# A decoder layer's attention with scores computed in both orientations, stacked operands moved by DMA, and cross-attention scores with keys in the array

**Profile.** One profiled execution on the slowest core, in us unless ns is written; L12 is line 12 of the kernel. 1 busy time (PEld: TensorE's weight loads), 2 busy tenths in 40 slices (PEclk: granted clock), 3 DMA queues, 4 the chain that ended last, 5 costly groups with the idle time before them and its releaser, 6 DMA issues.

```text
span 866.2 us, 15008 instructions
## 1 busy us (share of the span) xinstructions
PE 805.0 (93%) x4904; PEld 626.9 (72%) x4904; DVE 590.9 (68%) x896; ACT 406.9 (47%) x746; POOL 402.7 (46%) x493
## 2 busy tenths in 40 slices
PE   5899989999999989997999999999999999968995
PEld 4788857777777667675877778787787777746873
DVE  4977788888888958354575756757666675666535
ACT  2100068888888854333535454353643626434111
POOL 3521343333334244476565564745547464453502
PEclk9899979999999999998999999999999999978898
DMA  8402000000000303111011110111102002000002
GB/s 319 164 13 81 4 1 1 0 0 0 0 0 0 121 14 106 42 42 56 15 51 44 36 48 24 48 36 36 48 24 61 0 0 97 0 0 1 2 1 97
DMA packets 18438, 35.40 MB, mean 41 GB/s; under 512 B 3056, under 2 KB 3824, under 8 KB 17776
## 3 DMA queue, kind: packets, MB, share of 16 engines
q1 hardware_dynamic: 18416, 35.12, 12.3%
HBM read 33.02 MB, written 2.10 MB: 41 GB/s over the span
## 4 chain that ended last, share of the span: by engine, by line
PE 64%; DVE 16%; issue 10%; POOL 7%; ACT 2%; DMA 1%; DVEq 0%; POOLq 0%; SPq 0%; ACTq 0%
PE ps L1244 23%; PE ps L1248 13%; PE ps L1486 7%; PE ps L1368 5%; PE ps L1449 5%; DVE wxs L747 3%; PE ps L1475 3%; PE ps L1338 3%; PE ps L1341 2%; DVE vwa L1014 2%; DVE vwb L1014 2%; PE ps L1445 1%; DVE prob L988 1%; PE ps L1584 1%; POOL xres L382 1%
## 5 line engine op out<-in xcount | busy, mean ns | idle before, releaser
L1244 PE MATMUL ps<-x1T,wqs 128*128 128x512 f32 x768 | 190.1, 397 | 1.4 <-DVE x1T L938 1.4
L1244 PEld LDWEIGHTS ps<-x1T,wqs 128*128 128x128 f32 x768 | 143.8, 190 | 31.5 <-DVE x1T L938 1.6
L612 ACT ACTIVATE sq<-ps 128x512 f32<-128x512 f32 x64 | 38.2, 596 | 123.3 <-PE ps L1244 122.9
L879 DVE TENSOR_REDUCE small<-ps 128x4 f32<-128x1024 f32 x64 | 78.0, 1218 | 6.0 <-PE ps L1341 2.9
L883 DVE TENSOR_TENSOR sb<-ps,small 128x1024 f32<-128x1024 f32 x64 | 78.3, 1224 | 2.2
L521 ACT ACTIVATE sb<-sb 128x1024 f32<-128x1024 f32 x64 | 68.0, 1063 | 16.6 <-DVE sb L883 16.6
L492 ACT ACTIVATE pts<-ps 128x512 f32<-128x512 f32 x128 | 70.1, 604 | 10.8 <-PE ps L1248 10.7
L492 ACT ACTIVATE qkt<-ps 128x512 fp32r<-128x512 f32 x64 | 38.4, 601 | 73.6 <-PE ps L1248 73.6
L399 POOL TENSOR_TENSOR prob<-prob,maskx 128x512 f32<-128x512 f32 x32 | 41.9, 1311 | 60.0 <-DVE prob L988 60.0
L1248 PE MATMUL ps<-identf,sb 128*128 128x128 f32 x512 | 68.7, 277 | 1.1 <-ACT sb L521 0.7
L1449 PEld LDWEIGHTS ps<-KTx,qT 128*128 128x128 f32 x512 | 59.6, 191 | 13.2 <-issue 13.2
(11 more groups left out here) (162 smaller groups left out, 1541.0 us busy)
## 6 DMA issues: line engine op xcount, KB each, us to landing
wqraw<-in_wqT SPq DMA_DIRECT2D x32, 256.0 KB, 2.6
wxraw<-in_woT SPq DMA_DIRECT2D x32, 256.0 KB, 2.6
wraw<-in_wqkv SPq DMA_DIRECT2D x3, 1024.0 KB, 12.3
kvraw<-in_wkT SPq DMA_DIRECT2D x2, 1024.0 KB, 6.7
kvraw<-in_wvT SPq DMA_DIRECT2D x2, 1024.0 KB, 10.8
xraw<-in_xT SPq DMA_DIRECT2D x8, 256.0 KB, 2.8
xres<-in_x SPq DMA_DIRECT2D x8, 256.0 KB, 2.6
out_y<-fout SPq DMA_DIRECT2D x8, 256.0 KB, 2.0
```

The costliest lines, as they stand in the source:

```text
L879: nc.vector.tensor_reduce(top_of(c), scores_of(c), AX.X, ALU.max).then_inc(s_max, 1)
L1244: last = mm(dst, left(a, k), right(b, k), start=at_ == 0, stop=at_ == len(n) - 1)
```

**Timings so far.**

| what | number |
|---|---|
| time, median of 3 (lowest to highest) | 866.52 us (865.61 to 867.16) |
| span of the profiled execution | 866.2 us |
| TensorE, VectorE, ScalarE, GpSimd busy, whole span | 805.0, 590.9, 406.9, 402.7 us |
| the same, attention at 121 to 310 us (189 us) | 187.0, 162.8, 164.8, 68.0 us |
| the same, a loop of cross-attention at 430 to 476 us (46 us) | 44.7, 28.6, 19.6, 29.5 us |
| TensorE waits for VectorE's output sums (L1020), 400 to 820 us | 9.3 us, 9 times |

**Computes.**

```python
qkv = hidden_states @ qkv_w + qkv_b
q, k, v = jnp.split(qkv, 3, axis=-1)
...
q = _rope(q, cos, sin)
k = _rope(k, cos, sin)
scores = jnp.einsum('bqhd,bkhd->bhqk', q, k) * scale
scores = scores + (1.0 - causal) * MASK_VAL
probs = jax.nn.softmax(scores, axis=-1)
ctx = jnp.einsum('bhqk,bkhd->bqhd', probs, v).reshape(b, s, e)
return ctx @ out_w + out_b
...
q = (hidden_states @ q_proj_w.T).reshape(B, Q, NUM_HEADS, HEAD_DIM).transpose(0, 2, 1, 3)
q = rmsnorm(q, q_norm_w)
scores = jnp.einsum('bhqd,bhkd->bhqk', q, k) * scale + attention_mask
...
x = _layernorm(x + _L0_attn_ref(...), axis=-1)
x = _layernorm(x + _L0_xattn_ref(...), axis=-1)
x = _layernorm(x + _L0_ffn_ref(...), axis=-1)
```

**Patch.** Queries and keys are now transposed once per tile of 128 tokens in the projection stage, split into high and low parts, and put together by DMA from SBUF to SBUF into stacks of 53 rows (three times 16 channels, four rows for a shift, one for the mask), 24 transfers for each batch. Each quad's scores are computed with queries on the partitions for the maximum alone; the maxima are transposed (four rows) and copied by ScalarE into the shift rows, and the scores are computed again with keys on the partitions, with the shift in the contraction. The exponential reads those from PSUM and its output goes to the values product without a transpose. The last tile's rotation, transposes and split are spread over early quads. In cross-attention the keys (64 per batch) are the weights and the queries move, 256 columns in each of four matmuls; the result is copied by ScalarE and transposed back. The casts of the cross-attention output weights (`wx_high`) go from VectorE to ScalarE, as do the casts of the projection's input tiles. SBUF addresses are rearranged.

```diff
+KS = 3 * D + 5
...
+        stk = at("stk", 110, [P, 2, 2, 4, 4, SEQ], F32R)
+        cpt = at("cpt", 174, [P, 2, 4, 4, SEQ], F32R)
+        pt = at("pt", 36, [P, 2, 2, 2, 2, SEQ], F32)
...
+            def stack_rows(b, par, hp, group):
+                rows = slice(D * (2 * hp + par), D * (2 * hp + par + 1))
+                row = 64 * par + (0, D, 2 * D + 5)[group]
+                pieces = (slice(0, 4, 2), slice(0, 4, 3), slice(1, 3))[group]
+                sp.dma_start(stk[row:row + D, 1 - b % 2, :, hp, :, :].bitcast(F32).rearrange("p a c k -> p a (c k)"),
+                             cpt[rows, b % 2, pieces, :, :].bitcast(F32).rearrange("p a c k -> p a (c k)")
+                             ).then_inc(d_stk[b], 16)
...
+            sp.wait_ge(qk_hi, 4)
+            sp.wait_ge(qk_lo, 4)
+            stack_batch(0, between)
+            sp.wait_ge(qk_hi, 8)
+            sp.wait_ge(qk_lo, 8)
+            stack_batch(1)
...
+            for b in range(2, B):
+                sp.wait_ge(qk_hi, 4 * b + 4)
+                sp.wait_ge(qk_lo, 4 * b + 4)
+                sp.wait_ge(t_mm, 4 * HQ * (b - 1))
+                stack_batch(b)
...
+            def shift_out(i):
+                act.wait_ge(m_tr, i + 1)
+                for par in range(2):
+                    copy(shift_rows(i, par), ps[0:4, 6, 0:SEQ].unsqueeze(1).broadcast_to([4, 2, SEQ])
+                         ).then_inc(m_sb, 1)
+            def exps(i, u):
+                act.wait_ge(t_mm, 4 * i + u + 1)
+                if u == 0 and i >= 2:
+                    act.wait_ge(pv, i - 1)
+                nc.scalar.activation(pt[:, i % 2, u // 2, u % 2, :, :], heads(ps[:, 4 + u % 2, :], 2), ACT.Exp,
+                                     scale=0.25).then_inc(s_exp, 1)
...
+            for k in range(1, NI + 2):
+                if k <= NI:
+                    shift_out(k - 1)
+                if k >= 2:
+                    exps(k - 2, 0)
+                    exps(k - 2, 1)
+                    exps(k - 2, 2)
+                    exps(k - 2, 3)
...
-            def less_max(i, par, c):
-                dve.wait_ge(s_max, 2 * i + c + 1)
-                tt(sb[:, par, c].rearrange("p (j r) k -> p r j k", r=2), scores_of(c), over(top_of(c), SEQ),
-                   ALU.subtract).then_inc(s_free, 1)
...
+                    if n == 1 and 1 <= t < NT - 1:
+                        if t >= 2:
+                            pe.wait_ge(qk_lo, 2 * t - 2)
+                        turn_qk(t - 1, 0)
+                        turn_qk(t - 1, 1)
...
+            def natural(i, c):
+                if c == 0 and i % HQ == 0:
+                    pe.wait_ge(d_stk[i // HQ], NSTK)
+                if c == 0 and i >= NI // 2:
+                    pe.wait_ge(m_zero, 2 * (i - NI // 2) + 2)
+                if i == 0:
+                    pe.wait_ge(qkv_free, 3 * NT + (2, 4)[c])
+                else:
+                    pe.wait_ge(s_max, 2 * i + c - 1)
+                for hp in range(2):
+                    for par in range(2):
+                        mm(ps[:, 2 * c + par, hp * SEQ:(hp + 1) * SEQ], stack(i, par, 0, hp)[:, c * P:(c + 1) * P],
+                           stack(i, par, 1, hp), start=hp == 0, stop=False)
+                for par in range(2):
+                    last = mm(heads(ps[:, 2 * c + par, :], 2)[:, :, c * P:(c + 1) * P], diagb[:],
                               causb[:].unsqueeze(1).broadcast_to([P, 2, P]), start=False, stop=True)
                 last.then_inc(s_mm, 1)
-            def turn_probs_pair(i, par, half, last_two=False):
...
+            def turn_max(i):
+                pe.wait_ge(s_max, 2 * i + 2)
...
+                for c in range(2):
+                    last = turn(ps[0:4, 6, c * P:(c + 1) * P], top_of(i, c))
+                last.then_inc(m_tr, 1)
+            def turned(i, kc):
+                if kc == 0:
+                    pe.wait_ge(m_sb, 2 * i + 2)
+                if i == 0 and kc == 0:
+                    pe.wait_ge(qkv_free, 3 * NT + 6)
+                else:
+                    pe.wait_ge(s_exp, 4 * i + 2 * kc)
+                for hp in range(2):
+                    for par in range(2):
+                        mm(ps[:, 4 + par, hp * SEQ:(hp + 1) * SEQ], stack(i, par, 1, hp)[:, kc * P:(kc + 1) * P],
+                           stack(i, par, 0, hp), start=hp == 0, stop=False)
+                for par in range(2):
+                    mm(heads(ps[:, 4 + par, :], 2)[:, :, kc * P:(kc + 1) * P], causb[:],
+                       diagb[:].unsqueeze(1).broadcast_to([P, 2, P]), start=False, stop=True).then_inc(t_mm, 1)
+            def values(i):
+                pe.wait_ge(s_exp, 4 * i + 4)
...
+                for kc in range(2):
+                    for j in range(4):
+                        last = mm(ps[32 * j:32 * j + 2 * D, 7, 0:SEQ], vst[:, i % 2, kc, j, :],
+                                  pt[:, i % 2, kc, j % 2, j // 2, :], start=kc == 0, stop=kc == 1)
...
+            for k in range(NI + 2):
+                if k < NI:
+                    natural(k, 0)
+                if 1 <= k <= NI:
+                    turn_max(k - 1)
+                if k >= 2:
+                    turned(k - 2, 0)
+                if k >= 3:
+                    values(k - 3)
+                if k < NI:
+                    natural(k, 1)
...
+                if k >= 2:
+                    turned(k - 2, 1)
...
+                if k >= 3:
+                    turn_out(k - 3)
...
-                for t in range(NT):
-                    last = mm(ps[:, 2, t * XS:(t + 1) * XS], qT[:, j % 2, t * P:(t + 1) * P],
-                              KTx[:, g, t // 2 * XS:(t // 2 + 1) * XS], start=True, stop=True)
+                for pair in range(2):
+                    for d in range(2):
+                        b = 2 * pair + d
+                        last = mm(ps[XS * d:XS * (d + 1), 2, pair * SEQ:(pair + 1) * SEQ],
+                                  keyc[:, b * XS:(b + 1) * XS], qT[:, j % 2, b * SEQ:(b + 1) * SEQ],
+                                  start=True, stop=True)
                 last.then_inc(sx_mm, 1)
+            def turn_scores(g, j):
+                h = XR * g + j
...
+                pe.wait_ge(st_sb, h + 1)
+                natural_ = ps[:, 2, :].rearrange("p (a d c k) -> p a d c k", a=2, d=2, c=2)
+                for pair in range(2):
+                    for c in range(2):
+                        last = turn(natural_[:, pair, :, c, :], sT[:, pair, c * P:(c + 1) * P])
+                last.then_inc(st_tr, 1)
```

More of the change, by code:

```diff
@@ L74, in decoder_layer @@
-        orders = at("orders", c0 + 6.8125, [P, NE], F32)
-        small = at("small", c0 + 7, [P, 256], F32)
+        causb = at("causb", c0 + 1, [P, P], BF16)
+        diagb = at("diagb", c0 + 1.25, [P, P], BF16)
+        ropes = at("ropes", c0 + 1.5, [P, 2, 2, D], F32)
+        mhalf = at("mhalf", c0 + 1.75, [P, 8], F32)
+        orders = at("orders", c0 + 1.78125, [P, NE], F32)
+        wqn = at("wqn", c0 + 1.8125, [P, 1], F32)
+        wkn = at("wkn", c0 + 1.875, [P, 1], F32)
+        wqk = at("wqk", c0 + 1.9375, [P, 1], F32)
@@ L140, in decoder_layer @@
         wts = at("wts", 175, [P, 8, NT], F32)
-        d_const, d_ctx, d_wo, d_f = map(sem, ("d_const", "d_ctx", "d_wo", "d_f"))
+        d_const, d_ctx, d_wo, d_f, d_crow, d_bias = map(
+            sem, ("d_const", "d_ctx", "d_wo", "d_f", "d_crow", "d_bias"))
+        d_stk = [sem(f"d_stk{b}") for b in range(B)]
         d_out = [sem(f"d_out{n}") for n in range(2)]
@@ L187, in heads, with place, stack, shift_rows @@
             return ap.rearrange("p (a b) -> p a b", a=n)
-        def pt_bank(j):
-            return (6, 0)[j % 2]
+        def place(i):
+            return 1 - i // HQ % 2, i % HQ // 2, 2 * (i % 2)
+        def stack(i, par, a, hp):
+            slot, chunk, first = place(i)
+            return stk[64 * par:64 * par + KS, slot, a, first + hp, chunk, :]
+        def shift_rows(i, par):
+            slot, chunk, first = place(i)
+            return stk[64 * par + 2 * D:64 * par + 2 * D + 4, slot, 0, first:first + 2, chunk, :]
+        def compact(t, piece):
+            return cpt[:, t // 2 % 2, piece, :, (t % 2) * P:(t % 2 + 1) * P]
+        def turned_bank(t, a):
+            return 6 if t == NT - 1 else 6 + a
+        LAST_ROTATION = range(2, 8)
+        LAST_TURNS = (8, 9)
+        def const_of(par):
+            first = 64 * par + 2 * D
+            return slice(first, first + 5), first
+        def rotated(t):
+            return qlast if t == NT - 1 else qrot
+        def top_of(i, c):
+            return small[:, 112 + 8 * (i % 2) + 4 * c:116 + 8 * (i % 2) + 4 * c]
         def vws(b):
@@ new lines, in stack_batch, with const_rows @@
+            def stack_batch(b, third=None):
+                for n in range(6):
+                    group = n // 2
+                    for hp, par, g in ((n % 2, 0, group), (2 + n % 2, 1, (group + 1) % 3),
```

(191 more changed lines are left out.)

384 lines of the change are left out of this document (176 added, 208 removed).

**Effect.** Run time went down by 7.6%.

The changed kernel took 800.26 us (797.71 to 803.41), against 866.07 us for the kernel before in the same comparison: a ratio of 0.9241, with a 95% interval of 0.9214 to 0.9268. The profiled execution after the change spans 795.9 us, against 866.2 us; it is the fastest of the four of the changed kernel (797.71 us), so the traces differ by 70.3 us where the medians differ by 65.8 us. Between the same points of TensorE's timeline the two traces divide as follows (each duration is the difference of two start times).

What follows compares the result with a forecast made beforehand. TensorE was taken to bound attention and projections, and its work to count fully in cross-attention. From 866.5 us: 28 less in attention, 10.5 given back (projection transposes, pipeline), 13 less for cross-attention scores, 3 for casts: 833 us, range 812 to 852.

Steps and rivals of the forecast that it cites:

- TensorE sets the pace: Attention before the change: TensorE was said to bound it, one quad of heads every 6.09 us with no idle between.
- the values product's 1.55 us: Attention, per quad: the product's 1.55 us was kept within the 5.0 us left to TensorE, though it might get shorter.
- the serial exchange of scores and exponentials: Attention: with one pair of banks, each half of the turned scores waits for the previous half's exponentials; 5.2 us per quad expected.
- a deeper pipeline: Attention: filling and draining a deeper pipeline was to give back about 5 us.
- The order of the column groups: Attention, values product: it may get shorter than 1.55 us because its matmuls now alternate column groups; no size given.
- ScalarE's load before: Attention, per quad: ScalarE's work put at about 6.1 us before, falling to 3.6 us.
- Projections: Projection stage, which TensorE also bounds: 48 added transposes were to give back about 5.5 us.
- The stacking transfers: Some 3.1 MB per batch, expected to land behind the projections and behind earlier quads.
- Cross-attention scores: Cross-attention, on TensorE: the new scores with transposes were to save some 0.4 us x 32 = 13 us.
- The casts moved off VectorE: Cross-attention: VectorE loses four casts per group, which shortens a few waits for it, about 3 us.

**Why the prediction was right in direction and wrong in size.**

The forecast was 833 us, 33 us less; the kernel took 800.26 us, 65.8 us less.

**The main cause of the measured outcome is the attention: 51.6 of the 70.3 us that the profiled execution lost.** Its quad went from 6.09 to 4.50 us. Two things make this up. About 0.5 us of the old quad were not TensorE's work at all: with one wait for a copy taken away and VectorE's maximum halved, the kernel before ran its quads in 5.61 us and took 851.62 us, with all its transposes. The other 1.1 us are TensorE's own work: 24 transposes less, 2.8 us, and a second set of scores and the maxima's transposes more, 130.50 - 129.84 + 128.08 - 126.98 = 1.76 us (the rest, 0.07 us, is the values product, 1.07 us in that run and 1.00 us now). That TensorE's work counts fully after the change is shown by the run with sixteen transposes per quad put back for 20 quads: 835.41 us, 35.15 us more, where 20 x 1.75 us make 35.0.

**The step that failed: "TensorE sets the pace" before, with "no idle between", and so the values product's 1.55 us taken as its own time.** The prediction carried that 1.55 us over to 5.0 us per quad, and added 0.2 us for the serial exchange of scores and exponentials. That an engine busy nearly all of a stretch sets its pace did not hold here: TensorE was busy 187.0 of 189 us, and part of that was a wait. In fact the product is 1.0 us; 0.55 us of it was a wait of the fourth head's column group for ScalarE's last copy, unseen because the other three groups were at work in that time. With that wait alone removed from the kernel before, its product took 1.06 us and its time did not move (ratio 0.9999, 0.9976 to 1.0021): a loop through exponential, copies, transposes, scores, maximum and subtraction closed in 6.06 us as well. The change removed the copies of the probabilities and the subtraction, and with them both loops.

In microseconds, the step was wrong by 0.55 x 32 = 17.6 us for the product. Two smaller terms were wrong too: 0.2 x 32 = 6.4 us for an exchange that did not cost anything (ScalarE waits for TensorE about 1 us per quad, not the other way round), and 5 us for a deeper pipeline. The last did not appear in the profiled execution: beyond 32 quads the stage had 207.2 - 32 x 6.09 = 12.3 us before and 155.65 - 32 x 4.50 = 11.7 us after. These are 29.0 us, against the 28.6 us between the 23 us that the prediction had net for this stage and the 51.6 us measured.

Part of that last term is the clock and not the pipeline. In the kernel before, TensorE's granted clock was 0.50 (its level of 1.2 GHz) from 113 to 122 us, as the attention began; it fell during a wait of 2.00 us for GpSimd, 1.6 us of work behind one of 0.94 us for ScalarE. In the changed kernel's profiled execution it was 1.00 (2.4 GHz) up to the end of the stage. In the run that changes only the casts in cross-attention the attention is the changed kernel's, and there the clock was 0.50 from 120 to 124 us, behind waits of 0.59 and 0.30 us for VectorE that the changed kernel's execution has too: its second values product began 18.2 us after the first scores instead of 16.2. With such a fall in both kernels the stage would have lost some 2 us less, an estimate from these traces, and as much of the 5 us for the pipeline would have shown.

The Trainium skill, Perfetto Trace Analysis, section Identifying the Most-Contended Engine, says that the busy share of matmuls is not a good measure of how close a kernel is to its roofline, because pipelined instructions look smaller in the trace, and names the share of peak flops and the busy share of weight loads instead. This trace agrees that the matmul share misleads, but the other way round: 187.0 busy of 189 us looked like more work than it was, for it held the wait. The weight-load share alone would have misled too: it was 138.3 of 189 us before (73%), where the same instructions also ran in 5.61 us per quad, and 70.8 of 127 us after (56%), where added work on TensorE was paid in full.

**The order of the column groups** was taken for the reason that the product might shorten. With the order put back in the changed kernel the product took 1.02 us instead of 1.00 and the kernel 803.23 us, so the order has no share that these runs can tell: 0.02 x 32 = 0.6 us by the rows, and of the 4.7 us between the traces 2.65 lie at the start of the attention, where the granted clock was 0.82 instead of 1.00.

**ScalarE's load before: misread, without effect on the sum.** The forecast had it at about 6.1 us per quad; 164.8 busy of 189 us are 5.3 us per quad of 6.09 us. It fell to 93.9 of 127 us, 3.3 us per quad, where 3.6 us were forecast.

**Projections: right.** 48 more transposes were forecast at 5.5 us; the stage grew from 67.1 to 72.3 us.

**The stacking transfers: right.** No wait of TensorE in the attention is put down to them; the first scores start at 111.85 us, right behind the last projection.

**Cross-attention scores: about right.** Forecast was 0.4 us of TensorE per head, 13 us in all. The rows give 1.84 + 0.14 us before (scores, then the norms' two transposes) and 1.02 + 0.22 + 0.35 us after, 0.39 us per head and 12.5 us in all; with the old scores put back the kernel took 808.94 us, 8.7 us more. The traces of these two agree with the rows: cross-attention holds 12.7 us less of TensorE's work with the new scores, and 3.1 us more of its idle time; its waits for ScalarE's copies of the scores and the queries, 2.4 us, are not there with the old scores. So 9.6 us of the stage are left, and the time shows 8.7, where the changed kernel's own times differ by up to 5.7 us.

**The casts moved off VectorE: right mechanism, wrong size.** They were given 3 us. With the four casts per group put back on VectorE, the kernel took 811.80 us, 11.5 us more (9.7 us more in cross-attention, by the traces), and TensorE waited 12.0 us in nine waits for the output sums, against 1.3 us in two. The casts, 3.8 us of VectorE's time per group, stood in its order ahead of a sum that the second next output product needed. The wait is 1.53 us there and was 1.03 us in the kernel before; that the shorter scores bring that product earlier is the likely reason, and no run shows it by itself. The two parts put back one at a time account for 9.6 + 9.7 = 19.3 of the 22.5 us that cross-attention lost.

**What to carry to other kernels.**

A row of matmuls without gaps is not proof that TensorE sets the pace, when small matmuls run side by side in column groups: one group's wait is covered by the others (0.55 us of 1.55 us here). Compare the same product's time where its inputs are all there, or with the wait taken away, before adding up TensorE's rows. And when two engines are close to their limits, look for the loop that leads through all of them: taking one wait out can give nothing (0.9999) until the next loop is cut (0.9839), and a change that removes a stage of it gains more than its rows.

**What the runs showed of the hardware that was not expected.**

Matmuls into different groups of 32 columns do not wait for one another's place in the program. In the run with the order put back, the two matmuls of one head follow each other in the program, four records in one column group; yet the first records of all four groups started within 0.04 us (130.80 to 130.84), and a new set of four started 0.22 to 0.24 us later each time, at 131.04, 131.26 and 131.47. The kernel before shows it without a guess at which record belongs to which group: the last record of each of the first three heads, known by the semaphore that it updates, started at 136.97, 136.98 and 137.05, behind the fourth head's first record at 136.86, though all of them stand ahead of it in the program. The Trainium skill, TensorE: Matmul & The Clock Gate, section The mechanism (of row and column tiling), says that matmuls start and end strictly in program order; these start times show another order across column groups, and the ends in a trace are modelled, so they decide nothing here.

Two matmuls of 64 columns of weights side by side also share the array: eight records of 256 columns took 1.02 us, started in pairs within 0.01 us (402.98 and 402.99, 403.25 and 403.25, and so on), against 0.57 us for eight in four groups of 32. One group by itself, the fourth head's in the kernel before, started a record every 0.22 to 0.24 us, so eight one after another would take about 1.8 us, an estimate from that.
